# Cross-attention layers with an MLP: the seams between the phases rearranged, and the weights loaded in four groups

## The diff under test

The order of the ring's jobs is now a list for each stretch, and a schedule chains the stretches for both halves without an outer loop. The first step and the last step of an attention are "late" steps: the layer norm of the other pair (L), its statistics, and its query projection (Q) follow the context products (C), between the outputs (O). The last attention step, with the layer norm of pair 0 for the MLP, holds no projections. The MLP's first hidden blocks (F) of pair 0 come ahead of the layer norm of pair 1; the next phase's transposes (X, Y) lie between the MLP's output products (G). The last attention runs its two weight groups as one sequence of eight units. Weights are loaded and split in four groups of 1024 columns, the gelu output has a buffer of its own (`gel`), and loads of x and of the context and the stores are issued by SyncE. The diff is cut to the lists, the schedule, the load order and the attention steps of each engine, in the order SyncE, GpSimd, DVE, TensorE; the lines that it removes are those of the kernel shown above. ScalarE writes the high part of each job in the same order, and splits the four groups where GpSimd does.

```diff
+def each(kind, p, n=4):
+    return [(kind, p, k) for k in range(n)]
+
+
+Q, K, T, V, C, O = ([(kind, 0, k) for k in range(4)] for kind in "QKTVCO")
+
+STEP = Q[:2] + K[:2] + T[:2] + [V[0], C[0]] + T[2:] + [V[1], C[1]] + O
+
+
+def late_step(p):
+    return (K[:2] + T[:2] + [V[0], C[0]] + T[2:] + [V[1], C[1]] + each("L", p) + O[:2] + Q[:2] + O[2:])
+
+
+LAST = T[:2] + [C[0]] + T[2:] + [C[1]] + O[:2] + each("L", 0) + O[2:]
+PRO = each("Y", 0) + K[:2] + [V[0]] + each("Y", 1) + [V[1]] + each("L", 0) + Q[:2]
+PRO_NEXT = K[:2] + V[:2] + each("L", 0) + Q[:2]
+F0, F1, G0, G1J = each("F", 0), each("F", 1), each("G", 0), each("G", 1)
+MLP_IN = F0 + each("L", 1) + G0[:3] + F1 + G0[3:] + G1J
+MLP_IN2 = MLP_IN[2:]
+MLP_MID = F0 + F1 + G0 + G1J
+MLP_L1 = F0 + F1 + G0 + G1J[:2] + each("X", 0) + G1J[2:] + each("X", 1)
+MLP_CTX = F0 + each("Y", 0) + F1 + G0 + each("Y", 1) + G1J
...
 def l1_plan():
+    plan = [("q", 0, 0), ("k", 0, 0), ("v", 0, 0), ("v", 0, 1), ("q", 0, 1), ("s", 0, 0), ("s", 0, 1), ("k", 0, 1)]
+    for u in range(UNITS):
         for h in range(G1):
+            nu, nh = u + (h + 2) // G1, (h + 2) % G1
+            if nu < UNITS:
+                plan.append(("s", nu, nh))
+            plan += [("t", u, 2 * h), ("t", u, 2 * h + 1)]
+            if u or h:
+                plan.append(("c", u, h - 1) if h else ("c", u - 1, G1 - 1))
+            if u:
+                plan += {0: [("v", u, 0), ("v", u, 1)], 1: [("x", u - 1, 1)], 4: [("o", u - 1, 0)],
+                         5: [("o", u - 1, 1)]}.get(h, [])
             if h == 6:
+                plan.append(("x", u, 0))
+            if u < UNITS - 1 and h in (2, 3, 6, 7):
+                plan.append(("qk"[h in (3, 7)], u + 1, h // 4))
+    u = UNITS - 1
+    return plan + [("c", u, G1 - 1)] + each("L", 0) + [("x", u, 1)] + F0[:2] + [("o", u, 0), ("o", u, 1)]
...
+    for h in range(HALVES):
+        n0 = h * W_HALF
+        put(1, Seg("pro", PRO_NEXT if h else PRO, h, n0, scores=B_STEP))
+        for a in range(2):
+            n = n0 + a * HP
+            put(1, Seg("step", late_step(1), h, n, phase=a, p=0, late=True, scores=B_STEP))
+            put(HP - 1, Seg("step", STEP, h, n, phase=a, p=1, scores=B_STEP),
+                Seg("step", STEP, h, n + 1, phase=a, p=0, scores=B_STEP))
+            if a == 0:
+                put(1, Seg("step", late_step(0), h, n + HP - 1, phase=1, p=1, late=True, scores=B_STEP))
+            else:
+                put(1, Seg("last", LAST, h, n + HP - 1, phase=2, p=1))
+        n = n0 + SET_MLP
+        put(1, Seg("mlp_in", MLP_IN, h, n, phase=2))
+        put(FG - 2, Seg("mlp", MLP_MID, h, n + 1, phase=2))
+        put(1, Seg("mlp_l1", MLP_L1, h, n + FG - 1, phase=2))
+        xs = segs[-1][1][0]
+        put(1, Seg("l1", L1_JOBS, h, n0 + SET_L1, phase=3, scores=UNITS * G1, src=xs))
+        n = n0 + SET_MLP2
+        put(1, Seg("mlp_in", MLP_IN2, h, n, phase=4))
+        put(FG - 2, Seg("mlp", MLP_MID, h, n + 1, phase=4))
+        put(1, Seg("mlp_ctx" if h < HALVES - 1 else "mlp_end",
+                   MLP_CTX if h < HALVES - 1 else MLP_MID, h, n + FG - 1, phase=4))
+    return segs
...
+            def load_set(n, src):
+                load(WQ, n, src)
+                load(WK, n, src)
+                load_pa(n, src)
+                load(WV, n, src)
+                load(WO, n, src)
...
+            def step(s, i):
+                p, n = s.p, s.set(i)
                 for j in range(B_STEP):
+                    norm(s.score(j - B_STEP, i), j, p0[:, j, :, 0:SEQ])
+                if s.late:
+                    rstd_of(1 - p, ln_of(s, 1 - p), EPS_LN)
                 if p == 0:
+                    split_lo(WO, n)
+                v_lo(s, i, 1 - p, 0)
                 if p == 0:
+                    if not s.late:
+                        split_lo(WQ, n + 1)
+                    split_lo(WK, n + 1)
+                v_lo(s, i, 1 - p, 1)
+                if s.late:
+                    ln_lo(s, 1 - p)
+                    if p == 0:
+                        split_lo(WQ, n + 1)
                 if p == 0:
+                    split_lo(WV, n + 1)
+                if s.late and p == 0:
+                    next_phase(s.h, s.phase)
+
...
+            def step(s, i):
+                p, n = s.p, s.set(i)
+                q = 1 - p
+                ln = ln_of(s, q) if s.late else None
+                if s.late:
+                    dve.wait_ge(ring_free, s.begin() + 4)
+                    if s.phase == 0:
+                        dve.wait_ge(x_ld[q], 16 * TP * (s.h + 1))
+                    ln_stats(q, ln)
+                else:
+                    q_lo(s, i)
+                k_lo(s, i, 0)
+                if p == 1:
+                    dve.wait_ge(hi_done, s.job(K[1], i) + 1)
+                    before = sets_before(s) + 1
+                    bias_k(before if i is None else i + before)
+                k_lo(s, i, 1)
+                t_lo(s, i, 0)
+                t_lo(s, i, 1)
+                stage_v(s, i, V[0], n + p)
+                c_lo(s, i, 0)
+                t_lo(s, i, 2)
+                t_lo(s, i, 3)
+                if s.late:
+                    normalise(q, ln, False)
+                stage_v(s, i, V[1], n + p)
+                c_lo(s, i, 1)
+                if s.late:
+                    dve.wait_ge(ph_ld, 32 * (s.h * PHASES + s.phase + 1))
+                    stage_ln(s, q)
+                    dve.wait_ge(ring_free, s.job(O[0]) + 4)
+                    add_out(s, i, O[0], p * TP)
+                    add_out(s, i, O[1], p * TP + 1)
+                    q_lo(s, i)
+                else:
+                    dve.wait_ge(ring_free, s.job(C[1], i) + 5)
+                b = [s.score(j, i) for j in range(B_STEP)]
+                nmax(b[0], 0, 0, SEQ + 1, SCALE0)
+                nmax(b[1], 1, 1, SEQ + 1, SCALE0)
+                if not s.late:
+                    add_out(s, i, O[0], p * TP)
+                    recip(b[0], 0)
+                    add_out(s, i, O[1], p * TP + 1)
+                    recip(b[1], 1)
+                    nmax(b[2], 2, 0, SEQ + 1, SCALE0)
+                    add_out(s, i, O[2], p * TP + 2)
+                    recip(b[2], 2)
+                    nmax(b[3], 3, 1, SEQ + 1, SCALE0)
+                    add_out(s, i, O[3], p * TP + 3)
+                    recip(b[3], 3)
+                else:
+                    add_out(s, i, O[2], p * TP + 2)
+                    recip(b[0], 0)
+                    recip(b[1], 1)
+                    nmax(b[2], 2, 0, SEQ + 1, SCALE0)
+                    add_out(s, i, O[3], p * TP + 3)
+                    recip(b[2], 2)
+                    nmax(b[3], 3, 1, SEQ + 1, SCALE0)
+                    recip(b[3], 3)
+                    ins = add_row(q, ln)
+                    if q == 1:
+                        ins.then_inc(ph_used, 1)
+
...
+            def step(s, i):
+                p, n = s.p, s.set(i)
+                q = 1 - p
+                if not s.late:
                     if p == 1:
+                        pe.wait_ge(w_lo[WQ], n + 2)
+                    q_jobs(s, i, q)
+                if p == 1:
+                    pe.wait_ge(w_lo[WK], n + 2)
+                if s.late and s.phase == 0:
+                    pe.wait_ge(ring_free, s.begin() + 4)
+                k_jobs(s, i, q)
+                p_transposes(s, i, 0)
+                p_transposes(s, i, 1)
+                if p == 1:
+                    pe.wait_ge(w_lo[WV], n + 2)
+                proj_v(s, i, V[0], [(cT, q * TP), (cT, q * TP + 1)])
+                pe.wait_ge(ring_free, s.job(T[1], i) + 5)
+                pe.wait_ge(tmp_done, s.stage0(i) + 2)
+                context(s, i, 0, p)
+                p_transposes(s, i, 2)
+                p_transposes(s, i, 3)
+                proj_v(s, i, V[1], [(cT, q * TP + 2), (cT, q * TP + 3)])
+                pe.wait_ge(ring_free, s.job(T[3], i) + 5)
+                context(s, i, 1, p)
+                b = [s.score(j, i) for j in range(B_STEP)]
+                if s.late:
+                    ln_transposes(s, q, ln_of(s, q))
+                    if p == 0:
+                        pe.wait_ge(w_lo[WO], n + 1)
+                    pe.wait_ge(ring_free, s.job(C[1], i) + 5)
+                    output(s, i, 0)
+                    output(s, i, 1)
+                    pe.wait_ge(tmp_done, s.stage(("L", q, 3)) + 3)
                     if p == 1:
+                        pe.wait_ge(w_lo[WQ], n + 2)
+                    q_jobs(s, i, q)
+                    pe.wait_ge(ring_free, s.job(Q[1], i) + 5)
+                    scores(b[0], 0)
+                    scores(b[1], 1)
+                else:
+                    pe.wait_ge(ring_free, s.job(K[1], i) + 5)
+                    scores(b[0], 0)
+                    scores(b[1], 1)
+                    if p == 0:
+                        pe.wait_ge(w_lo[WO], n + 1)
+                    pe.wait_ge(ring_free, s.job(C[1], i) + 5)
+                    output(s, i, 0)
```

(217 more changed lines are left out.)

1439 lines of the change are left out of this document (701 added, 738 removed).

## What the kernel has to compute

```python
def _L0(x, ctx):
    x = x + _cross_attention(_layer_norm(x, ln1_scale, ln1_offset), ctx, ...)
    x = x + _cross_attention(_layer_norm(x, ln2_scale, ln2_offset), ctx, ...)
    h = _layer_norm(x, ln_mlp_scale, ln_mlp_offset)
    return x + jax.nn.gelu(h @ w_fc1 + b_fc1, approximate=False) @ w_fc2 + b_fc2

def _cross_attention(q_in, kv_in, ...):          # H, K = 16, 128
    qh, kh, vh = q_in @ wq + bq, kv_in @ wk + bk, kv_in @ wv + bv
    kh, vh = concatenate([kh, bias_k]), concatenate([vh, bias_v])
    weights = jax.nn.softmax(einsum('bqhk,bthk->bhqt', qh, kh) / sqrt(K))
    return einsum('bhqt,bthk->bqhk', weights, vh) @ wo + bo

def _L1(ctx, latents, mask):                     # NH, DH = 16, 32
    h = jnp.concatenate([ctx, latents], axis=1)
    q, (kmat, v) = latents @ q_w + q_b, split(h @ kv_w + kv_b)
    attn = softmax(where(full_mask, einsum('bkhd,bnhd->bhkn', q, kmat) / DH, -inf))
    out = rmsnorm(einsum('bhkn,bnhd->bkhd', attn, v) @ out_w + out_b + latents, postnorm_w)
    return jax.nn.gelu(out @ mlp_w1 + mlp_b1) @ mlp_w2 + mlp_b2 + latents
```

## Baseline

| | before |
|---|---|
| time, median of 3 runs | 3852.26 us |
| span of the profiled execution | 3852.4 us |
| TensorE matmuls busy (PE) | 3509.7 us, 91% |
| VectorE busy (DVE) | 1957.8 us, 51% |
| ScalarE busy (ACT) | 1731.7 us, 45% |
| GpSimd busy (POOL) | 1340.6 us, 35% |
| share of the chain that ended last | PE 72%, issue 10%, DVE 7%, POOL 5%, ACT 3% |

### One profiled run, no edit

How to read it: one execution, slowest core, us unless ns; L and a number is a source line. 1 busy time by engine, 2 the same in 40 slices (tenths; PEclk the granted TensorE clock), 3 DMA queues, 4 the chain that set the end, 5 groups by cost and what they waited for, 6 DMA issues and landing times.

```text
span 3852.4 us, 59765 instructions
## 1 busy us (share of the span) xinstructions
PE 3509.7 (91%) x19904; PEld 3021.7 (78%) x19904; DVE 1957.8 (51%) x3584; ACT 1731.7 (45%) x3649; POOL 1340.6 (35%) x1389
## 2 busy tenths in 40 slices
PE   6999979999989898979969999799998898989798
PEld 5888878888868677767858888688887786867676
DVE  4544455444442585763254445454444426857632
ACT  3444434444433475753334444344443335757533
POOL 4333333333322333342233333333433322333422
PEclk8999999999989898989989999899999998989899
DMA  2111101111111201002221111011101111010112
GB/s 99 44 41 33 49 25 33 44 41 33 49 33 49 62 18 33 23 28 66 71 72 33 49 30 44 25 44 33 49 30 44 33 60 51 22 37 18 29 61 71
DMA packets 55971, 164.70 MB, mean 43 GB/s; under 512 B 20576, under 2 KB 20576, under 8 KB 48032
## 3 DMA queue, kind: packets, MB, share of 16 engines
q1 hardware_dynamic: 45792, 125.55, 10.5%
q0 software_dynamic: 10048, 37.55, 3.3%
HBM read 142.10 MB, written 8.39 MB: 39 GB/s over the span
## 4 chain that ended last, share of the span: by engine, by line
PE 72%; issue 10%; DVE 7%; POOL 5%; ACT 3%; DMA 2%; POOLq 0%; DVEq 0%; ACTq 0%
PE ring L964 58%; PE ring L986 6%; PE ring L1186 3%; PE scores L964 2%; PE scores L1166 2%; PE scores L1168 1%; DVE arena L676 1%; POOL w_lo L329 1%; ACT arena L507 1%; DVE nm L696 1%; POOL arena L346 1%; POOL probs L361 1%; DVE arena L922 1%; ACT probs L517 1%; ACT arena L641 1%
## 5 line engine op out<-in xcount | busy, mean ns | idle before, releaser
L964 PE MATMUL ring<-w_hi,arena 128*128 128x512 f32 x2176 | 732.8, 401 | 36.1 <-DVE arena L676 22.1
L329 POOL TENSOR_TENSOR w_lo<-w_raw,w_hi 128x1024 fp32r<-128x1024 f32 (+1 forms) x163 | 499.1, 3062 | 450.7 <-ACT w_hi L499 449.3
L361 POOL TENSOR_SCALAR probs<-probs,rc 128x256 f32<-128x256 f32 (+1 forms) x768 | 412.8, 555 | 446.6 <-DVE rc L702 446.3
L517 ACT ACTIVATE probs<-scores,nms 128x257 f32<-128x257 f32 (+1 forms) x768 | 411.5, 544 | 329.6 <-DVE nms L698 326.5
L986 PE MATMUL ring<-ident,probs 128*128 128x128 f32 x2368 | 363.8, 305 | 178.2 <-DVE probs L730 66.9
L964 PEld LDWEIGHTS ring<-w_hi,arena 128*128 128x128 f32 x2176 | 413.2, 190 | 141.0 <-DVE arena L676 35.7
L964 PE MATMUL ring<-hT_hi,w_hi 128*128 128x512 f32 (+1 forms) x1280 | 478.9, 374 | 17.3 <-DVE arena L830 17.3
L692 DVE TENSOR_TENSOR res<-ring,res 128x512 f32<-128x512 f32 x416 | 287.6, 691 | 381.1 <-PE ring L964 380.1
L964 PE MATMUL ring<-hT_lo,w_hi 128*128 128x512 f32 (+1 forms) x1280 | 475.6, 372 | 0.0
L964 PE MATMUL ring<-hT_hi,w_lo 128*128 128x512 f32 (+1 forms) x1280 | 474.9, 371 | 0.0
L986 PEld LDWEIGHTS ring<-ident,probs 128*128 128x128 f32 x2368 | 304.5, 158 | 216.1 <-issue 181.4
(11 more groups left out here) (97 smaller groups left out, 6320.1 us busy)
## 6 DMA issues: line engine op xcount, KB each, us to landing
w_raw<-wsets SPq DMA_DIRECT2D x53, 1024.0 KB, 4.7
w_raw<-wsets SPq DMA_DIRECT2D x106, 512.0 KB, 3.7
vr_raw<-vrows SPq DMA_DIRECT2D x53, 256.0 KB, 4.2
arena<-arena POOLq DMA_DIRECT2D x32, 256.0 KB, 3.2
probs<-ctx POOLq DMA_DIRECT2D x5, 1024.0 KB, 8.2
res<-x POOLq DMA_DIRECT2D x4, 1024.0 KB, 9.8
latents<-res POOLq DMA_DIRECT2D x4, 1024.0 KB, 8.6
arena<-arena POOLq DMA_DIRECT2D x32, 128.0 KB, 2.2
```

The costliest lines, as they stand in the source:

```text
L329: ins = g.tensor_tensor(W[1][:, lo:lo + width], w_raw[:, lo:lo + width], f32(W[0][:, lo:lo + width]), ALU.subtract)
L361: ins = g.tensor_scalar(dst[:, q, :], dst[:, q, :], rc[:, j, q:q + 1], 1.0, ALU.mult, ALU.mult)
L517: ins = a_.activation(dst[:, q, :], S[sp][:, q, 0:width], ACT.Exp, bias=nms[:, j, q:q + 1], scale=scale, accum_out=rsum[:, j, q:q + 1])
L964: ins = t_.matmul(dst, lhs[a], rhs[b], start=(k == 0), stop=(k == n - 1))
```

## On the chip

Change in run time: -4.2%.

The changed kernel takes 3690.35 us (median of four runs, 3688.14 to 3698.83) against 3852.2 us before in the same session: a ratio of 0.9584 (95% interval 0.9571 to 0.9598), so 162 us faster. The prediction of 3615 us, between 3560 and 3665 us, was too low by 75 us.

A forecast was written before the change was run, and what follows sets the result against it. The prediction took TensorE to bound the kernel, with 418 us lost at seams between phases. With 182 us staying lost (50 + 2 × 66), 236 us are saved, so 3852 becomes about 3616; it predicted 3615 us, between 3560 and 3665.

The forecast's parts named there:

- TensorE bounds the kernel: Whole kernel: TensorE is the limiting engine, busy for 3509.7 of 3852.4 us, with lost time sitting at the seams.
- a seam costs its idle time and a lower clock together: At the seams: lost time is length less busy time times granted clock, 418 us in all before the change.
- the five seams in the middle of a half: Seams from between the attentions to before the last MLP: 167.3 us lost per half, 66 to stay.
- The two seams between and behind the cross-attentions: Between the attentions and before the first MLP: 31.2 and 34.8 us lost per half, 15 us to stay at each.
- the one before the last MLP: Seam ahead of the last MLP: 43.4 us lost per half, 15 us to stay lost.
- the other two of the masked attention: Before the masked attention and between its weight groups: 26.0 and 31.9 us lost per half, 15 and 6 to stay.
- GpSimd paces the chain: Late steps: GpSimd's part of the chain before the query projection takes 1289 ns a tile, covered by only two output jobs.
- The failed step: Attention steps: ScalarE (45% busy) and GpSimd (35%) have room for the weight splits, which speaks against a slower kernel.
- The sum: Whole kernel: 418 us lost at the seams less 182 us that stay lost, so 236 us saved.
- four groups as the way to a slower kernel: Attention steps: each waiting for a weight group, 4.2 us in 64 steps (269 us), gives 3885 us; slower has chance 0.02.
- The second failed step: Start and second half's beginning: 44.3 and 39.5 us lost before, of which 30 and 20 us were to stay.

## Afterwards

### Why the prediction was wrong

The kernel was forecast at 3615 us, at most 3665 us, and took 3690.35 us.

The main cause of the measured 162 us is that at the masked attention's three seams (before it, between its two weight groups and before the last MLP) TensorE now has work of the next stretch to do while the last steps of the one before finish, so that it waits less and its granted clock falls less (from 0.83, 0.81 and 0.75 in these stretches to 0.94, 1.00 and 0.91). Comparing the times at which the n-th matmul starts in both kernels, these three seams gained 155 us of the 166 us between the two profiled executions, 38, 64 and 53 us for both halves together. The seams before the first MLP and between the two cross-attentions gained 43 us, and the kernel's end 10 us; the beginnings of the halves and the ordinary steps of the cross-attentions lost 42 us. One of the three seams was put to the test: with the drain between the weight groups put back the kernel took 3722.2 us, 32 us more. The other seams were not put back one by one, so for them the cause is read from the traces and not shown by a run. In the cross-attentions the cover matters too: with the layer norm's chain put behind the outputs in the six late steps the kernel took 3789.31 us, 99 us more. That is the price of leaving the changed order uncovered and not a share of the 162 us, as the kernel before ran the chains of both pairs in one seam in place of two, and lost less there than this one.

Point by point:

- **That TensorE bounds the kernel, and that a seam costs its idle time and a lower clock together: right.** The seams counted (length less busy time times granted clock) lost 418 us before and 234 us after. With the seam between the weight groups put back, TensorE's idle time rose by 5.6 us in a half and the loss by 14.6 us, since the granted clock of that stretch fell from 1.00 to 0.90; a count of idle time alone would have missed more than half.
- **What is saved at the five seams in the middle of a half: right in sum, by luck in part.** 203 us were forecast for both halves and 198 us measured by the n-th matmul. The two seams between and behind the cross-attentions gained 43 us in place of 72, the one before the last MLP 53 us in place of 57, and the other two of the masked attention 102 us in place of 74. That GpSimd paces the chain, at 1289 ns a tile (1279 ns in the changed kernel's layer norms), holds: with its pass done for half of the columns the kernel took 3663.15 us, 27 us less.
- **The failed step: that inside an attention there is room for the weight copies on ScalarE and GpSimd, as they are busy for 45% and 35% of the time.** The sum had nothing for it. A new wait of 0.99 us appeared in every second step, and it was 33 us in all: with the copies put back in their old place between the instructions of ScalarE, and the four groups kept, the kernel took 3657.68 us. The prediction named four groups as the way to a slower kernel, but as a wait for a group that comes late. What came late was not a weight. Two copies of 1.05 us stood in ScalarE's program ahead of the high parts that TensorE's next context product needed, and in its timeline those high parts start only behind the copies; that ScalarE is busy for 45% said nothing on that.
- **The second failed step: the terms of the two beginnings of a half, of which 30 us and 20 us were to stay lost.** They kept 50.4 and 35.3 us, counted as the forecast was. By the n-th matmul they cost 9 us more than before, where 34 us were to be saved: the largest miss, 42 us. The prediction gave no reason for these two terms. In the prologue DVE does the statistics only behind the last value stage, and TensorE waits 11.1 us at the start and 9.1 us in the second half for the normalised rows; with the statistics ahead of the key projections' low parts the kernel took 3676.59 us, 14 us less. The rest is open: the traces show that at the start the waits for the context's loads got 15.5 us shorter and that the two pairs' chains now stand in two places, with 7.7 us of waits at each beginning for GpSimd's low parts, but no run took this apart.

Together these make up the difference: 42 us at the two beginnings, 33 us in the ordinary steps and 5 us at the five seams, less 10 us at the kernel's end, which was not in the sum, are 70 us. The rest of the 75 us is that the medians lie 162 us apart and the two profiled executions 166 us. With the copies on ScalarE put back and the statistics early in one kernel it took 3645.1 us, inside the range that had been given, as it was with the copies put back alone.

### What to carry to other kernels

Overlapping the tail of one phase with the head of the next is worth more than its idle time, as the granted clock falls less: 60 us of busy time beside 106 us of idle time for the whole change, and 23 us beside 12 us for the seam between the weight groups alone. What is left is the chain's slowest pass, here GpSimd's. Splitting a chain by pair, so that it runs more often, pays only where other work covers it. When an edit moves small side work such as weight copies to another place in an engine's program, read which result stands right behind them in that engine's timeline and who waits for it: an engine that is half idle can still be late by 1 us in every second step. The order inside a prologue deserves the same look, as statistics that depend on an early load can go ahead of other work. And when the matmuls stay the same, compare the times at which the n-th one starts: it says where the time went without any model of the clock.

### What the runs showed of the hardware

The clock's share was large. With one seam put back, 5.6 us more idle time in a stretch of 100 us came with a loss of 14.6 us there, at a granted clock of 0.90 in place of 1.00; over the whole kernel the change removed 106 us of idle time and 60 us of busy time with the same 19904 matmuls, while the mean granted clock went from 0.947 to 0.979. The Trainium skill (Perfetto Trace Analysis, "Matmul Optimizations") says that the matmul engine scales its power with its use, so matmuls should be issued back to back. These runs show the granted clock and not the power, and the clock agrees, with those numbers.
